# A two-layer attention and feed-forward kernel: a time table for each half, parts moved in two chunks, row transfers issued by SyncE, some normalisations on GpSimd

**Profiler page.** The page is one execution under the profiler, slowest core; times in us unless marked ns, Lnnn a source line. Parts: engine busy times, 40 slices in busy tenths (PEclk is TensorE's granted clock), DMA queues, the critical chain, the costliest instruction groups (busy, mean ns, idle before and its releaser), DMA issues.

```text
span 311.6 us, 6695 instructions; the slowest of 8 cores (307.0 to 311.6 us)
## 1 busy us (share of the span) xinstructions
PE 265.5 (85%) x2373; PEld 130.1 (42%) x2373; DVE 222.1 (71%) x477; ACT 190.7 (61%) x403; POOL 127.8 (41%) x265
## 2 busy tenths in 40 slices
PE   6887888978888989897988969988988988879884
PEld 2433333434345444443452434433445434434454
DVE  4748789888977966886159879888968897751221
ACT  2400147776777758677930386767877788679430
POOL 7006385371325284528504573451425234243060
PEclk9999799999999989999998999999999999999997
DMA  6676410036502000001442200045403000000000
GB/s 151 138 199 219 107 52 3 3 111 183 146 6 72 4 0 3 1 3 68 172 115 92 69 3 1 3 166 165 117 1 87 1 3 3 19 4 3 0 17 18
DMA packets 22689, 19.70 MB, mean 63 GB/s; under 512 B 2176, under 2 KB 20608, under 8 KB 22656
## 3 DMA queue, kind: packets, MB, share of 16 engines
q1 hardware_dynamic: 21888, 19.02, 21.1%
q10 hardware_dynamic: 768, 0.26, 0.4%
HBM read 10.88 MB, written 8.13 MB: 61 GB/s over the span
## 4 chain that ended last, share of the span: by engine, by line
PE 40%; DVE 27%; ACT 10%; SPq 7%; DMA 6%; issue 5%; POOL 2%; ACTq 1%; DVEq 0%; POOLq 0%
DVE neg_max L804 20%; PE o_bank L564 10%; PE vec_bank L534 6%; ACT probs L702 6%; PE act_bank L545 6%; PE vec_bank L686 6%; SPq L486 4%; PE o_bank L591 3%; DMA qk_stack<-max_rows 3%; PE act_bank L678 2%; PE act_bank L518 2%; DMA qk_dram<-parts 2%; DVE act_sb L867 2%; ACT fc_y L771 2%; PE vec_bank L665 1%
## 5 line engine op out<-in xcount | busy, mean ns | idle before, releaser
L804 DVE TENSOR_REDUCE neg_max<-vec_bank 128x1 f32<-128x512 f32 x256 | 161.3, 683 | 27.7 <-PE vec_bank L534 27.6
L702 ACT ACTIVATE probs<-act_bank 128x512 f32<-128x512 f32 x256 | 135.4, 601 | 36.7 <-PE act_bank L545 33.3
L534 PE MATMUL vec_bank<-qk_stack 64*128 64x512 bf16 x256 | 69.0, 387 | 15.3 <-DVE neg_max L804 8.7
L564 PE MATMUL o_bank<-probs,v_sb 128*32 128x256 f32 x1024 | 71.4, 388 | 0.7 <-ACT probs L702 0.7
L545 PE MATMUL act_bank<-qk_stack 64*128 64x256 bf16 x512 | 51.1, 274 | 6.1 <-ACT probs L702 2.8
L976 POOL CAST max_parts<-neg_max 128x8 bf16<-128x8 f32 x32 | 7.8, 244 | 97.5 <-DVE neg_max L804 97.4
L564 PEld LDWEIGHTS o_bank<-probs,v_sb 128*32 128x32 f32 x1024 | 31.2, 110 | 18.5 <-ACT probs L702 5.2
L534 PEld LDWEIGHTS vec_bank<-qk_stack 64*128 64x128 bf16 x256 | 18.3, 94 | 43.4 <-DVE neg_max L804 32.3
L545 PEld LDWEIGHTS act_bank<-qk_stack 64*128 64x128 bf16 x512 | 16.6, 94 | 44.1 <-ACT probs L702 15.4
L867 DVE SCALAR_TENSOR_TENSOR act_sb<-fc_t,fc_y 128x512 f32<-128x512 f32 x16 | 11.5, 719 | 18.9 <-ACT fc_t L775 18.9
L686 PE MATMUL vec_bank<-w,act_sb 128*128 128x128 f32 x128 | 17.9, 298 | 6.2 <-DVE act_sb L867 6.2
(11 more groups left out here) (85 smaller groups left out, 283.3 us busy)
## 6 DMA issues: line engine op xcount, KB each, us to landing
qk_stack<-qk_dram SPq DMA_DIRECT2D x7, 512.0 KB, 4.3
qk_dram<-parts SPq DMA_DIRECT2D x8, 384.0 KB, 3.3
qk_dram<-parts SPq DMA_DIRECT2D x4, 768.0 KB, 4.1
qk_stack<-qk_dram SPq DMA_DIRECT2D x11, 256.0 KB, 3.7
qk_dram<-parts SPq DMA_DIRECT2D x8, 128.0 KB, 4.6
qk_stack<-qk_dram SPq DMA_DIRECT2D x7, 128.0 KB, 3.4
x_all<-in_x SPq DMA_DIRECT2D x2, 256.0 KB, 4.3
q_int<-in_fc_q SPq DMA_DIRECT2D x2, 256.0 KB, 12.3
```

The source lines that it names most:

```text
L534: nc.tensor.matmul(vec_slot(("max", m, s))[:, :], q_stack[item % 2][rows, 2 * g + a, qt * P:(qt + 1) * P], k_stack[item % 2][rows, 2 * g + ...
L564: mm = nc.tensor.matmul(o_bank[32 * j:32 * j + 32, 0:HT], v_sb[item % 2][:, kc, col:col + VCOLS], probs[:, e % PBUF, s, a, :], start=kc == ...
L702: nc.scalar.activation(probs[:, u % PBUF, s].rearrange("p a n -> p (a n)"), act_bank[n % ACT_RING][:, :], ACT.Exp, scale=SCALE).then_inc(a ...
L804: nc.vector.tensor_reduce(neg_max[:, n % 2, qt, s:s + 1, a], vec_bank[place % VEC_RING][:, :], AX_X, ALU.max, negate=True).then_inc(vec_re ...
```

**Timings so far.**

| what | before |
|---|---|
| time, median of 3 runs | 314.37 us (313.03 to 317.77) |
| profiled execution, its own time | 313.38 us |
| its span on the slowest core | 311.6 us |
| spans of the 8 cores | 307.0 to 311.6 us |
| TensorE busy (matmuls) | 265.5 us, 85% |
| VectorE busy | 222.1 us, 71% |
| ScalarE busy | 190.7 us, 61% |
| GpSimd busy | 127.8 us, 41% |
| data moved by the core's 16 DMA engines | 19.70 MB |
| chain of waits by engine | PE 40%, DVE 27%, ACT 10%, SPq 7%, DMA 6% |

**Task.**

```python
# x: (16, 512, 128); 16 heads of width 8; feed-forward width 512
def attn(x, qkv_w, qkv_b, out_w, out_b):
    q, k, v = split(x @ qkv_w + qkv_b)             # each to heads (b, h, t, 8)
    q, k = apply_rotary(q), apply_rotary(k)
    weights = softmax(einsum('bhqd,bhkd->bhqk', q, k) * HEAD_DIM ** -0.5)
    return einsum('bhqk,bhkd->bhqd', weights, v).merge_heads() @ out_w + out_b

def ffn(x):
    h = (x - mean) * rsqrt(var + EPS) * ln_gamma + ln_beta
    y = silu(h @ dequant(fc1_q, fc1_scales) + fc1_bias)
    return x + 0.5 * (y @ dequant(fc2_q, fc2_scales) + fc2_bias)

x = x + attn_a(layernorm(x)); x = x + ffn(layernorm(x))
x = x + attn_b(layernorm(x)); x = x + ffn(layernorm(x))
```

**Modification.** Five things are done at once. The shared offsets `BEFORE`, `BEHIND`, `BEFORE_SOON` and `BEHIND_SOON` are replaced by tables with a time of its own for each job of each half; the setting up of the feed-forward weights and the filler matmuls have new times and counts. The parts are written to `qk_dram`, and read from it, in two chunks of partitions with a semaphore each; for the first item the partitions of the first two pairs of heads, which reach the stack by the picking matmuls, are no longer written. Of the 32 small row transfers of the maxima, 24 are issued by SyncE in place of ScalarE. Three input normalisations, one normalisation ahead of the feed-forward block and the SiLU of one half run on GpSimd. The last product of each half and its addition are done in two jobs of 128 tokens each. `LAG` and `GAP` stay at 10.

```diff
 LOADS = ((0, 2), (2, 4), (4, 8))
 PICKED = (0,)
 PICKS = LOADS[0][1]
-WARM_UP = (11, 47)
-WARM_STEPS = 11
+WARM_UP = (14, 37)
+WARM_STEPS = 10
 PART_DMAS = 5
-
-
-LAG, GAP = 10, 10
+CHUNK = 2 * HD * LOADS[-1][0]
+
+
+LAG = 10
+GAP = 10
 
 MAX_T, O_T = 3.6, 2.85
-CLEAR, WEIGHTS = 7.4, (0.4, 1.4, 2.4, 4.4)
+CLEAR = 5.4
+WEIGHTS = (-6.6, -1.1, 2.9, 4.4)
 PV_T = 1.75
-STACK_PIECES = (0, 1, 3, 6)
-STACK_AFTER = (None, None, 1, 8)
 V_FIRST = 3.2
 
-BEFORE = {"ln_stat": -1, "ln_in": 1, "x_t": 1.5, "qk": 3.5, "swap": 5.5, "rope": 5.5, "rope_sum": 6.55,
-          "split_hi": 9.5, "split_rest": 9.6, "first_parts": 7.7, "split_mid": 10.5, "split_lo": 12.1,
-          "other_parts": 12, "stack": 13, "v": 4.5}
+FIRST = ("ln_stat", "ln_in", "x_t", "qk", "swap", "rope", "rope_sum", "split_hi", "split_rest", "first_parts", "split_mid",
+         "split_lo", "other_parts", "stack", "v")
 BY_ITEM = ("first_parts", "other_parts", "stack")
-SECOND_SEQUENCE = (4, 14)
-
-BEHIND = {"x_biased": -6, "attn_t": 2.5, "out": 4, "ln_post": 5.5, "h_t": 8.5, "fc1": 10.5, "fc1_b": 11.5,
-          "silu": 11.5, "silu_b": 12.6, "x2_base": 13.5, "fc2": 13.5, "next": 17.5}
-
-
-SOON = (1, 3)
-BEHIND_SOON = {"x_biased": -6, "attn_t": 2, "out": 3, "ln_post": 4, "h_t": 6.5, "fc1": 7.5, "fc1_b": 8.7, "silu": 9.5,
-               "silu_b": 10.5, "x2_base": 7, "fc2": 11.5, "next": 12.5}
-BEFORE_SOON = {"ln_stat": -0.9, "ln_in": 0.9, "x_t": 3, "qk": 4.2, "swap": 5, "rope": 6.2, "rope_sum": 6.25,
-               "split_hi": 9, "split_rest": 9.6, "first_parts": 7.5, "split_mid": 10.6, "split_lo": 11.1,
-               "other_parts": 11.5, "stack": 12.5, "v": 10}
-
+ON_POOL = {'xn': (3, 4, 6), 'hn': (0,), 'silu': (5,)}
+ROWS_ON_SYNC = (0, 1, 2, 3, 4, 5, 6, 7, 8, 9, 10, 11, 16, 17, 18, 19, 24, 25, 26, 27, 28, 29, 30, 31)
+PICK = 27.55
+STORE = 30.45
+SPINS = ((2.9, 4), (5, 3), (9.3, 6), (9.5, 2), (12.4, 2), (13.4, 6))
+
+BEFORE = {
+    ('ln_stat',): (0.4, 11.9, 19.25, 14.78, 17.15, 16.18),
+    ('ln_in',): (4.8, 14.2, 20.27, 16.55, 19.15, 16.2),
+    ('x_t',): (6.0, 15.2, 23.85, 18.35, 21.85, 17.35),
+    ('qk',): (7.9, 18.3, 24.95, 20.65, 23.75, 18.75),
+    ('swap',): (10.9, 19.5, 27.25, 22.05, 26.05, 21.05),
+    ('rope',): (8.0, 18.0, 24.35, 19.95, 25.25, 18.35),
+    ('rope_sum',): (10.65, 19.75, 28.7, 22.1, 27.2, 20.1),
+    ('split_hi',): (16.2, 22.7, 29.05, 23.25, 28.95, 21.85),
+    ('split_rest',): (15.5, 21.0, 31.15, 25.75, 28.05, 22.75),
+    ('split_mid',): (17.6, 24.0, 34.65, 25.95, 29.95, 24.15),
+    ('split_lo',): (16.8, 27.2, 33.55, 29.25, 32.75, 27.25),
+    ('v',): (11.9, 19.3, 27.75, 30.75, 28.55, 22.95),
+    ('first_parts',): (22.7, 20.15, 24.25),
+    ('other_parts',): (22.71, 23.05, 24.76),
+    ('stack', 0): (29.0, 32.65, 25.45),
+    ('stack', 1): (31.61, 34.66, 25.46),
+    ('stack', 2): (35.5, 34.67, 32.35),
+    ('stack', 3): (38.6, 35.18, 33.36),
+}
+
+BEHIND = {
+    ('x_biased',): (-10.25, -12.45, -12.65, -11.65, -5.45, -10.55, -20.15, -14.35),
+    ('attn_t',): (5.65, 4.95, 5.55, 3.45, 5.65, 6.65, 7.25, 3.85),
+    ('out',): (8.35, 5.35, 6.15, 5.75, 6.55, 7.85, 8.15, 6.25),
+    ('post_stat',): (8.57, 5.97, 6.37, 5.87, 6.56, 8.87, 8.97, 6.26),
+    ('ln_post',): (8.95, 7.85, 7.75, 6.35, 10.05, 11.55, 10.05, 10.35),
+    ('h_t',): (12.55, 8.95, 10.75, 8.45, 10.45, 12.45, 12.95, 12.05),
+    ('fc1', 0): (15.25, 10.65, 14.35, 10.25, 11.35, 16.45, 14.25, 20.75),
+    ('fc1', 1): (16.65, 12.55, 14.65, 12.35, 14.45, 18.65, 18.05, 26.85),
+    ('silu', 0): (15.55, 14.15, 10.75, 12.55, 14.75, 17.55, 20.75, 26.25),
+    ('silu', 1): (17.35, 14.16, 15.15, 13.05, 18.15, 20.95, 20.76, 26.26),
+    ('x2_base',): (15.55, 13.25, 13.85, 6.55, 13.75, 22.45, 17.65, 27.85),
+    ('fc2', 0): (18.65, 14.75, 16.85, 15.65, 18.35, 23.05, 27.65, 38.55),
+    ('fc2', 1): (18.86, 14.76, 16.86, 15.66, 20.36, 24.2, 27.66, 40.06),
+}
 
 def max_step(m):
...
         jobs.append((time, len(jobs), (kind,) + index))
 
-    def before(time, kind, u):
-        if kind not in BY_ITEM:
-            at(time, kind, u)
-        elif kind == "stack" and u % 2:
-            for i, dt in enumerate(STACK_PIECES if u > 1 else (0,) * len(STACK_PIECES)):
-                at(time + dt, kind, u // 2, i)
-        elif u % 2:
-            at(time, kind, u // 2)
-
-    def gather(time, item):
-        for pair in range(PICKS if item in PICKED else 0):
-            for side in (1, 0):
-                at(time + pair, "pick", item, pair, side)
-
-
     at(-50, "warm_up", 0)
-    for n, kind in enumerate(BEFORE):
+    for n, kind in enumerate(FIRST):
         for u in range(2):
-            before(n - 40 if kind != "v" else V_FIRST + u, kind, u)
+            if kind == "stack":
+                for i in range(2 * u, 2 * u + 2):
+                    at(n - 40, kind, 0, i)
+            elif kind in BY_ITEM:
+                if u:
+                    at(n - 40, kind, 0)
+            else:
+                at(n - 40 if kind != "v" else V_FIRST + u, kind, u)
         if kind == "x_t":
             at(n - 40, "pick_tables")
         if kind == "qk":
@@ -135,15 +156,17 @@
     for m in range(WARM_STEPS):
         at(max_step(m) + 0.32, "spin", "before", 2)
     at(max_step(STEPS // 2) + 0.25, "spin", "beside", 10)
-    for m in range(STEPS // 2 + 2, STEPS // 2 + GAP):
-        at(max_step(m) + 0.32, "spin", "between", 2)
+    for m in range(STEPS // 2, STEPS // 2 + LAG):
+        if max_step(m) > exp_step(STEPS // 2 - 1) + PV_T:
+            at(max_step(m) + 0.32, "spin", "between", 2)
     last = exp_step(STEPS - 1)
     for dt in (0, 1):
         at(last + dt, "spin", "beside", 4)
-    for dt, n in ((0.05, 4), (BEHIND_SOON["attn_t"] + 0.15, 3), (BEHIND_SOON["ln_post"] + 2.45, 6),
-                  (BEHIND_SOON["h_t"] + 0.15, 2), (BEHIND_SOON["silu"] + 0.05, 2), (BEHIND_SOON["silu_b"] + 0.05, 6)):
-        at(last + O_T + dt, "spin", "after", n)
-    gather(-0.1, 0)
+    for dt, n in SPINS:
+        at(last + dt, "spin", "after", n)
+    for pair in range(PICKS):
+        for side in (1, 0):
+            at(-0.1 + pair, "pick", 0, pair, side)
     for m in range(STEPS):
         at(max_step(m) + 0.3, "max", m)
         at(exp_step(m), "exp", m)
@@ -155,28 +178,22 @@
         if n % 2:
             at(exp_step(last) + PV_T + 0.05, "o_copy", n // 2)
             at(exp_step(last) + O_T, "o_t", n // 2)
-    starts = {2 + n: SECOND_SEQUENCE[n] for n in range(2)}
-    for u in range(HALVES):
-        t = exp_step(16 * u + 15) + O_T
-        behind = BEHIND_SOON if u in SOON else BEHIND
-        for kind, dt in behind.items():
-            if kind in ("fc1", "silu"):
-                at(t + dt + 0.1, kind, u, 0)
-            elif kind in ("fc1_b", "silu_b"):
-                at(t + dt + 0.1, kind[:-2], u, 1)
-            elif kind == "fc2" and u == HALVES - 2:
-                at(exp_step(STEPS - 1) + O_T + BEHIND["out"] + 0.2, kind, u)
-            elif kind != "next":
-                at(t + dt + 0.1, kind, u)
-        if u + 4 < HALVES:
-            starts[u + 4] = t + behind["next"]
-        else:
-            at(t + BEHIND["next"] + 10, "store", u)
-    for u, t in starts.items():
-        for kind, dt in (BEFORE_SOON if u - 4 in SOON else BEFORE).items():
-            before(t + dt + 0.1, kind, u)
-            if kind == "other_parts" and u % 2:
-                gather(t + dt + 0.2, u // 2)
+    for kind, times in BEFORE.items():
+        for n, time in enumerate(times):
+            for u in range(2 + n, 3 + n) if kind[0] not in BY_ITEM else range(n + 1, n + 2):
+                early = u < 4 if kind[0] not in BY_ITEM else u < 2
+                half = u - 4 if kind[0] not in BY_ITEM else 2 * u - 3
+                at(time + (0 if early else exp_step(16 * half + 15)), kind[0], u, *kind[1:])
+    for kind, times in BEHIND.items():
+        for u, time in enumerate(times):
+            at(time + exp_step(16 * u + 15), kind[0], u, *kind[1:])
+    for item in PICKED:
+        if item:
+            for pair in range(PICKS):
+                for side in (1, 0):
+                    at(PICK + pair + exp_step(32 * (item - 2) + 31), "pick", item, pair, side)
+    for u in range(HALVES - 4, HALVES):
+        at(STORE + exp_step(16 * u + 15), "store", u)
     return [job for _, _, job in sorted(jobs)]
 
 
              [job] if job[0] in ("v", "o_t", "out", "fc2") or job[0] == "pick" and job[3] == 0 else [])
 ACTQ = places(lambda job: [job + (0,), job + (1,)] if job[0] == "exp" else
               [job] if job[0] in ("x_t", "qk", "max_t", "attn_t", "h_t", "fc1") or job[0] == "pick" and job[3] == 1 else [])
+
+
+def finished(kind, u, *i):
+
+    by = u in ON_POOL[kind]
+    return int(by), sum((n in ON_POOL[kind]) == by for n in range(u + 1))
...
@@ -409,11 +433,69 @@
             eng.wait_ge(qk_split[h], 3 * (u // 2) + 2)
             eng.tensor_tensor(part(u, 2), rest[:, h], part(u, 1), ALU.subtract).then_inc(qk_split[h], 1)
 
+        def rows_in(eng, u):
+
+            half, g = divmod(u, 4)
```

(196 more changed lines are left out.)

**Predicted.** TensorE was taken to bound the steady stretches. From 314.4 us, 2.1, 3, 1.5 and 2.5 us came off and 0.5 us was added, giving 305.8 us; the forecast was 305.5 us, 298 to 313 us in 8 of 10 cases.

**Effect.** Faster: a run takes 3.2% less time than it did.

The changed kernel takes 304.44 us (302.02 to 306.54, 4 runs) against 314.01 us of the kernel before on the same chip: a ratio of 0.9681, 95% interval 0.9634 to 0.9729. That is 3.2% or some 10 us less.

The account below looks back on a forecast made before the run.

Parts of the forecast that it names:

- Steady stretches bound by TensorE: Between 60 and 84 us and 108 and 132 us: TensorE bounds the kernel, the change only fills idle time, about 3 of 24 us.
- The GpSimd term: Normalisations and SiLU moved to GpSimd, in halves with slack: longer there than on VectorE, 0.5 us of cost.
- The order: Reordered feed-forward work, halved last product and earlier next-layer start: 2.5 us off.
- The start: Before the third pair of heads is scored: fewer bytes and earlier reads, 2.5 us off less about 0.4 us for issues.
- The late rows: Row transfers of 4.84 and 4.99 us meeting the next stack's reads: spread reads and new times give back about 3 us.
- The rival: SyncE's rows queue behind parts and stack transfers: four waits of 3 us, ending at 316 us; no separate chance given.
- the issues: ScalarE loses 24 of 32 row issues, one on the chain with 0.60 us, most hidden: 1.5 us off in all.

**Why the forecast time held and half of its terms did not.**

The forecast was 305.5 us, and 304.44 us was measured. The steps behind it fared differently. Places in the kernel are named below by the steps of the exponentials, 128 in all and 16 to each half; their times are medians of the 8 cores in one profiled run of each kernel.

**The main cause.** The gain has two parts: the new order of the jobs, and four normalisations and one SiLU on GpSimd inside that order, with the row transfers issued by SyncE. The changed kernel stands at 0.968 of the old time. With the normalisations and SiLU back on VectorE it stood at 0.989 (310.3 us), with the rows back on ScalarE at 0.979 (306.7 us), with the new order alone at 0.988 (310.0 us), and with the same GpSimd moves in the old order at 1.016 (321.8 us). So of 3.2 points about 1.2 belong to the order alone. The other 2 go when the GpSimd moves are undone, and one of them when the SyncE issues are; without the GpSimd moves, SyncE and chunks give nothing that can be measured.

**Steady stretches bound by TensorE: half right.** The forecast took TensorE as the bound of the steady stretches. Its own row from 60 to 84 us has VectorE busier, 21.22 against 20.46 of 24 us, and the experiments show that what stands in VectorE's queue sets the time. Between steps 36 and 40 TensorE waited about 1 us for VectorE's reductions before, with an input normalisation among them. With this normalisation on GpSimd the four steps took 8.1 us in place of 9.8 us, on every core, in the new order and in the old one.

**The GpSimd term had the wrong sign.** The forecast priced it at 0.5 us of cost, by the longer duration of one operation on GpSimd. The duration was about right: the forecast took 894 ns for a 128x128 normalisation on GpSimd, and 796 ns was measured, against 342 ns on VectorE. What was missed is what stands behind the operation on an engine that works in order. With only the normalisation of half 0 back on VectorE the kernel took 307.2 us (0.973, with an interval that overlaps that of the changed kernel): VectorE waited 1.1 us for GpSimd's reciprocal root, worked 0.6 us, found four reductions waiting, and TensorE ran dry for 1.46 us. The steps 24 to 28 took 9.8 us in place of 7.0 us. On GpSimd the same normalisation follows the root without a wait, while VectorE reduces. In the old kernel these steps took 6.8 us with the normalisation on VectorE and no wait, so this move mends a place that the new order opens, where the one between steps 36 and 40 is a gain over the old kernel. The Trainium skill ("GPSIMD Engine Reference", Engine selection) puts GpSimd at about half VectorE's rate for two inputs and at "roughly line-rate" for one; the trace has 2.3 times as long for this operation with one input tile (796 / 342 ns), the measurement decides, and the move pays all the same.

**The clock was no term; it is no part of the gain over the old kernel, but it is part of what the GpSimd moves avoid.** Averaged over all cores and the fast runs, the granted clock was 0.980 in the changed kernel and 0.986 in the kernel before, so the clock did not help. With all the operations back on VectorE it was 0.970. Where TensorE ran dry its granted clock fell from 2.4 to 1.2 GHz. With half 0's normalisation on VectorE, a low stretch begins between 86 and 92 us on seven of the eight cores, and in the changed kernel on none between 80 and 110 us. The product of sixteen small matmuls then takes 1.74 us instead of 1.00 us. The steps 24 to 28 show how the loss divides there: 8.8 us on the core without a low stretch against 7.0 us in the changed kernel is the wait, and the further 0.7 to 1.3 us on the other seven is the clock. The Trainium skill ("TensorE: Matmul & The Clock Gate", What's actually happening) tells that half rate is the default and activity releases it; the falls behind TensorE's 1.46 us without work agree with this direction.

**The order was sized at 2.5 us and measured at 3.8 us** (1.2% of 314 us, by the kernel with the new tables and filler counts, the halved last product and none of the three moves; interval 2.4 to 5.2 us). It shows from step 32 to 64 (76.6 against 79.6 us) and from step 96 to 112 (27.0 against 28.9 us). Of the first, most is the pause between the layers: the last exponential of the first and the first of the second layer lie 20.8 us apart before and 18.5 us with the order alone. One thing has left it: the input statistics of the next half ran at 164.73 us between the reductions before, and in the changed kernel at 154.05 us, ahead of the first reduction at 155.21 us. The kernel with the order alone has them ahead of the reductions too; that this is what shortens the pause is read from the order of time and was not tested by itself.

Before:

```profile
163.53 1.28 DVE L804 TENSOR_REDUCE neg_max<-vec_bank 128x1 f32<-128x512 f32 x2
164.73 0.47 DVE L784 BATCH_NORM_STATS2 stats_in<-x_all 128x6 f32<-128x128 f32 x2
165.24 0.25 DVE L788 BATCH_NORM_AGGREGATE mv_in<-stats_in 128x2 f32<-128x6 f32 x2
165.40 2.45 DVE L804 TENSOR_REDUCE neg_max<-vec_bank 128x1 f32<-128x512 f32 x4
167.77 0.59 DVE L889 TENSOR_SCALAR xn<-x_all,mv_in,rstd_in 128x128 f32<-128x128 f32 x2
```

After:

```profile
154.05 0.49 DVE L870 BATCH_NORM_STATS2 stats_in<-x_all 128x6 f32<-128x128 f32 x2
154.57 0.25 DVE L874 BATCH_NORM_AGGREGATE mv_in<-stats_in 128x2 f32<-128x6 f32 x2
155.21 2.54 DVE L890 TENSOR_REDUCE neg_max<-vec_bank 128x1 f32<-128x512 f32 x4 [0.39 <-PE vec_bank L617]
```

**The start was right as a mechanism and worth nothing in the sum.** A net 2.1 us was forecast from fewer bytes and the earlier read. In the profiled runs the first exponential came at 39.3 to 41.2 us in the four kernels with two chunks and at 40.6 to 42.0 us in the four with one, so the start won about 1 us (an estimate, from these eight single profiles). The kernel with one chunk took 302.8 us, no more than the changed one. The ten issues of an item's writes in place of five fill SyncE's queue from 61.45 to 68.96 us. A row transfer whose data are ready at 66.20 us waits behind them until 69.00 us, and TensorE stood 2.66 us for it, on other cores up to 4.0 us. The steps 16 to 24 took 14.8 to 17.4 us on the cores of the changed kernel and 12.3 us on each core with one chunk.

**The late rows gave nothing back.** The forecast took 3 us off for the two row transfers that land late among the reads of the next stack, 4.84 and 4.99 us on the chain. In the changed kernel they are 3.39 and 6.92 us. All in all TensorE's weight loads stood 3.3 to 5.3 us for rows on the eight cores, against 0.6 to 3.8 us before. The first wait is the one of the last paragraph. The second, 2.67 us at 216 us on core 3 and 0.8 us or less there on the others, is on a transfer that ScalarE issued at 209.31 us, among seven reads of the next stack issued from 205.88 to 210.24 us; before, these reads were issued from 213.96 us on. That the reads hold it up is argued from this order, not tested.

**The rival showed up once, not four times.** The forecast named row transfers behind other transfers in SyncE's order as the way to a slower kernel, at four waits of 3 us and 316 us in the end (on its own sum of 305.8 us they make 317.8 us). One such wait is there, of 2.6 to 4.0 us, on all eight cores. The other side, ScalarE freed of 24 issues, was put at 1.5 us. With all rows issued by ScalarE again the kernel took 306.7 us, so the whole move is worth about 2 to 3 us with its one wait included; without the GpSimd moves it and the chunks together were worth nothing measurable (0.989 with them and 0.988 without). The traces offer a reason, not tested: with the rows on ScalarE and half 0's normalisation on VectorE, TensorE stood for a late row near step 24 on seven cores, so VectorE's wait of 1.1 us there cost little (7.2 us for the steps 24 to 28); with the rows on SyncE the late row comes earlier and the same wait costs its full 2.8 us.

**The total is close by luck.** The GpSimd term missed by some 7 us to the good (0.5 us of cost against 2.1 points of gain), and the order by 1.3 us. Against them stand the start, the late rows and the issues, 6.6 us together, of which nothing is left once the 2.1 points are counted to GpSimd.

What stays open: the input normalisations of halves 3 and 6 and the SiLU on GpSimd were not separated inside the new order, and the new order with the GpSimd moves alone, rows on ScalarE and one chunk, was not run.

**What to carry to other kernels.**

Price a move to a slower engine by what waits behind the operation on the engine that it leaves, not by its duration alone: a short operation that has to wait for another engine's result holds up everything in that queue. Then look at what waits for the operation itself, and lay the order around it: the same moves took 2 points off in one order and added 1.6 points in another, where TensorE stood behind 5.7 us of a SiLU on GpSimd. And count the issues on a queue that also carries small urgent transfers: five more issues held one such transfer back by 2.8 us and gave back what the earlier start had won.

**What the runs showed of the hardware.**

Writing half the partitions did not make an issue cheaper: the chunked writes show 0.57 us and more per issue in SyncE's queue between 61 and 69 us, against 0.36 to 0.46 us for four of the five over all 128 partitions. A small row transfer costs its issuer about the same on either engine, 590 ns on SyncE and 605 ns on ScalarE in the median. And TensorE without work for 1.46 us was followed, seven times in eight, by a fall of its granted clock to the lower level within 3 us. With the waits of 2.6 to 4.0 us for a row it was seven times in eight as well.
